# Attention block with a planned order: heads folded two at a time, normalisation on ScalarE, low halves on GpSimd, plan rules by stretches

### Which function is being tuned?

```python
xn = _layernorm(x, axis=-1)
# attention
q = einsum('bld,dhk->blhk', xn, Wq)
latent = einsum('bld,dc->blc', xn, Wkv_down)
k = einsum('blc,chk->blhk', latent, Wk_up)
v = einsum('blc,chk->blhk', latent, Wv_up)
attn = softmax(where(causal_mask, einsum('bqhd,bkhd->bhqk', q, k) / sqrt(64), neg_inf))
att = einsum('bqhd,hdo->bqo', einsum('bhqk,bkhd->bqhd', attn, v), Wout)
# the other branch
ffn = tanh(xn @ weight @ aux_weight1 @ aux_weight2 + bias)
out = x + att + ffn
```

### What was edited?

Four things. (1) The key weights of two heads are laid block-diagonally in a zeroed tile, so that one product of 128 rows folds two heads where two products of 64 rows did; the fold can start after part of the turned query weights is copied. The key weights are loaded and turned first. (2) The normalisation of the input, (x - mean) * rstd on VectorE, becomes x * rstd + (-mean * rstd) on ScalarE; one more small VectorE instruction makes the bias. In the opening, the other weights are turned before the latent product, and VectorE in place of ScalarE copies them. (3) The low half of each unit is subtracted on GpSimd. (4) The constants of the planning model (how many PV steps in a row, how far MAX leads, when late work goes first, assumed delays) are read from a table with a row for each 24 steps; no product of the body is added or removed.

```diff
-LN1_PARTS = 13
+LN0_PARTS, LN1_PARTS = 4, 14
...
-LATER = {"O": 600, "R": 300, "MT": 300, "Q": 300}
+LATER = {"MT": 300, "Q": 300}
-BATCH = 8
-SOON = 0
-LEAD = 14
+SEGMENT = 24
+RULES = [
+    (8, 14, 0, 1.5, 100, 600, 300),
+    (10, 13, 0, 2.5, 0, 1200, 0),
...
+    (8, 10, 0, 1.5, 100, 600, 300),
...
+    (10, 11, 0, 2.5, -300, 1200, 0),
...
+    (7, 12, 0, 1.5, 0, 1200, 0),
...
+    (8, 15, 0, 2.5, 100, 600, 300),
+]
+    def rule(self):
+        return RULES[min(self.n_st // (2 * SEGMENT), len(RULES) - 1)]
...
-                self.xn[key] = self.run("DVE", when, DVE_TIME[kind])
+                self.xn[key] = self.run("ACT", when, (760, 850))
...
-                self.normal[key] = self.run("DVE", when, DVE_TIME[kind])
+                self.normal[key] = self.run("POOL", when, (1300, 1350))
...
-        now = self.n_st / 2
+        now, lead, o_later = self.n_st / 2, self.rule()[1], self.rule()[5]
...
+            batch, _, self.soon, patience, slack = self.rule()[:5]
...
-            if n >= BATCH or (n and (ends or blocked) ):
+            if n >= batch or (n and (ends or blocked) ):
...
-            idle_act = self.free["ACT"] < now + 100
+            idle_act = self.free["ACT"] < now + slack
...
-            if late and (not st or step - late[1] > 1.5 or not idle_act):
+            if late and (not st or step - late[1] > patience or not idle_act):
...
-    plan += [("LN4", (0, k)) for k in range(2)] + [("W", "turn wq"), ("W", "turn wk")]
+    plan += [("LN4", (0, k)) for k in range(2)] + [("W", "turn wk"), ("W", "turn wq")]
...
-    plan += [*two_parts("Q", (0, 0)), ("QL", (0, 0)), *two_parts("Q", (0, 1)), ("KN", 0), ("QD", (0, 0))]
+    plan += [*two_parts("Q", (0, 0)), ("QL", (0, 0)), *two_parts("Q", (0, 1)), ("QD", (0, 0))]
-    plan += [("W", "turn others"), ("W", "fold aux"), *maxima[:2], ("QL", (0, 1)), ("QD", (0, 1)), maxima[2]]
-    plan += [("W", "fold wvo"), *maxima[3:6], ("W", "fold wff"), *maxima[6:]]
-    plan += [("Q0", (1, 0)), ("MT", 0), ("Q", (1, 0)), *two_parts("Q", (1, 1))]
+    plan += [("W", "turn others"), ("KN", 0), ("QL", (0, 1)), ("QD", (0, 1)), *maxima[:2]]
+    plan += [("W", "fold aux"), *maxima[2:5], ("W", "fold wvo"), *maxima[5:], ("W", "fold wff")]
+    plan += [("MT", 0), ("W", "split wvo"), *two_parts("Q", (1, 0)), *two_parts("Q", (1, 1))]
...
+            nc.gpsimd.memset(probs[:, 8, :], 0.0).then_inc(consts_made, 1)
...
-                pe.wait_ge(w_copied, 5)
                 c = int(what[-1])
-                for g in range(2):
-                    r = g * HD
-                    for j in range(HEADS // 2):
-                        last = nc.tensor.matmul(
-                            wq_banks[2 * c + g][:, j * LATENT:(j + 1) * LATENT],
-                            wqT[r:r + HD, j, c * P:(c + 1) * P], wkT[r:r + HD, j, :],
-                            start=True, stop=True)
-                    last.then_inc(w_full, 1)
+                for j in range(HEADS // 2):
+                    if c == 0 and j % 2 == 0:
+                        pe.wait_ge(w_copied, 3 + j // 2)
+                    last = nc.tensor.matmul(wq_banks[2 * c + j // 4][:, j % 4 * P:(j % 4 + 1) * P],
+                                            wqT[:, j, c * P:(c + 1) * P], wk_pairs[:, j, :],
+                                            start=True, stop=True)
+                    if j % 4 == 3:
+                        last.then_inc(w_full, 1)
...
+                elif kind == "LN4":
+                    b, k = key
+                    act.wait_ge(ln_chain, (b + 1) * (LN0_PARTS + LN1_PARTS))
+                    for i in (2 * k, 2 * k + 1):
+                        last = nc.scalar.activation(x_in[:, i, :], x_in[:, i, :], ACT.Identity,
+                                                    bias=ln[:, 3, i:i + 1], scale=ln[:, 1, i:i + 1])
+                    last.then_inc(xn_ready, 1)
...
-                    nc.vector.tensor_tensor(split_lo[:, slot, :], y[:, key % Y_SLOTS, :],
-                                            split_hi[:, slot, :].bitcast(F32),
-                                            ALU.subtract).then_inc(norm_lo, 1)
...
+                    nc.gpsimd.tensor_tensor(split_lo[:, slot, :], y[:, key % Y_SLOTS, :],
+                                            split_hi[:, slot, :].bitcast(F32),
+                                            ALU.subtract).then_inc(norm_lo, 1)
```

More of the change, by code:

```diff
@@ L102 @@
 LANDING = {"Q": 3500, "MT": 2300, "X": 7000, "XA": 5000, "RG": 3200, "RO": 2200, "RB": 4600}
-LATER = {"O": 600, "R": 300, "MT": 300, "Q": 300}
+LATER = {"MT": 300, "Q": 300}
 WIDTHS = {"PV": 32, "R": 32}
 INTO_PAIRS, INTO_QUADS, OUT_OF_TILES = 155, 100, 205
-BATCH = 8
-SOON = 0
 RING = 3
 F_AT = (1, 4, 8, 11, 15, 18, 29, 32)
-LEAD = 14
+SEGMENT = 24
+RULES = [
+    (8, 14, 0, 1.5, 100, 600, 300),
+    (10, 13, 0, 2.5, 0, 1200, 0),
+    (10, 13, 0, 2.5, 0, 1200, 0),
+    (8, 13, 0, 2.5, 0, 1200, 0),
+    (8, 14, 0, 1.5, 100, 600, 300),
+    (8, 10, 0, 1.5, 100, 600, 300),
+    (8, 10, 0, 1.5, 100, 600, 300),
+    (8, 10, 0, 1.5, 100, 2000, 300),
+    (10, 11, 0, 2.5, -300, 1200, 0),
+    (10, 11, 0, 2.5, -300, 1200, 0),
+    (10, 11, 0, 2.5, -300, 2000, 0),
+    (7, 12, 0, 1.5, 0, 1200, 0),
+    (8, 14, 0, 1.5, 100, 600, 300),
+    (8, 14, 0, 1.5, 100, 600, 300),
+    (8, 13, 0, 1.5, 100, 600, 300),
+    (10, 12, 0, 1.0, -300, 600, 0),
+    (10, 13, 0, 1.0, -300, 600, 0),
+    (10, 13, 0, 1.0, -300, 600, 0),
+    (8, 14, 0, 1.5, 100, 600, 300),
+    (7, 15, 0, 1.5, -300, 2000, 0),
+    (8, 14, 0, 1.5, 100, 600, 300),
+    (8, 15, 0, 2.5, 100, 600, 300),
+    (8, 15, 0, 2.5, 100, 600, 300),
+    (8, 15, 0, 2.5, 100, 600, 300),
+]
 class Order:
@@ L131, in __init__ @@
         self.max_at = list(itertools.accumulate([c[3] / (OCTET * P) for c in self.maxima],
-                                                initial=sum(block_of(u) + 1 for u in range(AHEAD)) - LEAD))
+                                                initial=sum(block_of(u) + 1 for u in range(AHEAD))))
         self.multiplied, self.down = {}, {(n, j) for n in range(2) for j in range(2)}
@@ L138, in __init__ @@
                   for n in range(BLOCKS)]
+        self.soon = 0
         self.xa_ready = {g: 0.0 for g in range(RING)}
@@ L262, in choices @@
                 if q is not None:
-                    out.append((max(q + LATER["Q"], self.earliest("MAX")), self.max_at[self.n_max], self.place_max))
+                    out.append((max(q + LATER["Q"], self.earliest("MAX")), self.max_at[self.n_max] - lead, self.place_max))
         if "P1" in self.open:
@@ L272, in choices @@
                 at, u = self.outs[0]
-                out.append((max(self.normal[u] + LATER["O"], bank), at, self.place_o))
+                out.append((max(self.normal[u] + o_later, bank), at, self.place_o))
             if self.n_f < len(self.f):
@@ L323, in place_st @@
         if g == 1 and s == block_of(u):
-            self.sums.append((self.masked[-1] + LATER["R"], u))
+            self.sums.append((self.masked[-1] + self.rule()[6], u))
     def place_max(self, ready):
@@ L430, in pv_batch @@
             u, s = self.steps[t]
-            if self.pv_ready(t) > at + SOON:
+            if self.pv_ready(t) > at + self.soon:
                 break
@@ L434, in pv_batch @@
                 fresh += 1
-                if sum(self.bank_free[b] <= at + SOON for b in HOMES["Y"]) < fresh:
+                if sum(self.bank_free[b] <= at + self.soon for b in HOMES["Y"]) < fresh:
                     break
@@ L460, in place_pvs @@
         self.n_pv += n
-        while self.sum_ready() <= self.free["PE"] + SOON:
+        while self.sum_ready() <= self.free["PE"] + self.soon:
             self.place_r(self.sum_ready())
@@ L497, in build @@
                 break
-            usable = [c for c in found if c[0] <= now + SOON]
+            usable = [c for c in found if c[0] <= now + self.soon]
             due = [c for c in usable if c[1] is not None and c[1] <= step]
             st = [c for c in usable if c[1] is None]
-            idle_act = self.free["ACT"] < now + 100
+            idle_act = self.free["ACT"] < now + slack
             late = max(due, key=lambda c: step - c[1], default=None)
-            if late and (not st or step - late[1] > 1.5 or not idle_act):
+            if late and (not st or step - late[1] > patience or not idle_act):
                 pick = late
@@ L546, in first_plan @@
         plan += [*two_parts("K", (0, side)), ("KL", (0, side))]
-    plan += [*two_parts("Q", (0, 0)), ("QL", (0, 0)), *two_parts("Q", (0, 1)), ("KN", 0), ("QD", (0, 0))]
+    plan += [*two_parts("Q", (0, 0)), ("QL", (0, 0)), *two_parts("Q", (0, 1)), ("QD", (0, 0))]
     maxima = [("MAX", c) for u in range(AHEAD) for c in max_chunks(u)]
-    plan += [("W", "turn others"), ("W", "fold aux"), *maxima[:2], ("QL", (0, 1)), ("QD", (0, 1)), maxima[2]]
-    plan += [("W", "fold wvo"), *maxima[3:6], ("W", "fold wff"), *maxima[6:]]
-    plan += [("Q0", (1, 0)), ("MT", 0), ("Q", (1, 0)), *two_parts("Q", (1, 1))]
```

(74 more changed lines are left out.)

### What did one profiled run look like?

How to read it: one execution, slowest core, us unless ns; L and a number is a source line. 1 busy time by engine, 2 the same in 40 slices (tenths; PEclk the granted TensorE clock), 3 DMA queues, 4 the chain that set the end, 5 groups by cost and what they waited for, 6 DMA issues and landing times.

```text
span 1975.7 us, 38820 instructions
## 1 busy us (share of the span) xinstructions
PE 1948.6 (99%) x13568; PEld 1322.7 (67%) x13568; DVE 1372.7 (69%) x3623; ACT 1148.9 (58%) x2203; POOL 1450.7 (73%) x1276
## 2 busy tenths in 40 slices
PE   9999999999999999999999999999999999999997
PEld 7666666667666666766666666766676766766754
DVE  4778666786577867677676875868667786676642
ACT  4565565565566665656565565555665655655652
POOL 0577678886877867877778876877768777787882
PEclk8999999999999999999999999999999999999999
DMA  3222121212222212122122222122221221212210
GB/s 111 71 66 57 47 61 47 80 52 52 55 60 76 63 42 60 52 80 53 44 62 62 71 61 52 45 62 67 60 70 48 75 51 47 66 49 55 60 42 20
DMA packets 117599, 116.50 MB, mean 59 GB/s; under 512 B 24092, under 2 KB 100764, under 8 KB 117404
## 3 DMA queue, kind: packets, MB, share of 16 engines
q1 hardware_dynamic: 117404, 114.02, 21.7%
HBM read 53.67 MB, written 8.91 MB: 32 GB/s over the span
## 4 chain that ended last, share of the span: by engine, by line
PE 89%; DVE 4%; issue 3%; ACT 2%; POOL 1%; DMA 1%; POOLq 0%; ACTq 0%; SPq 0%; DVEq 0%
PE ps L1044 23%; PE ps L969 21%; PE ps L1062 14%; PE ps L1026 13%; PE ps L1029 12%; PE ps L1089 3%; DVE split_lo L1339 2%; POOL p_sum L1464 1%; PE ps L1075 1%; PE ps L1121 1%; DMA q_hi<-q_hi 1%; ACT probs L1199 1%; PE ps L839 0%; ACT q_hi L1269 0%; PE ps L1002 0%
## 5 line engine op out<-in xcount | busy, mean ns | idle before, releaser
L1464 POOL TENSOR_TENSOR p_sum<-p_sum,probs 128x512 f32<-128x512 f32 x660 | 845.9, 1309 | 132.0 <-ACT probs L1199 130.7
L1199 ACT ACTIVATE probs<-ps 128x512 f32<-128x512 f32 x1152 | 662.9, 598 | 308.6 <-PE ps L1029 292.2
L1299 DVE CUSTOM_DVE_ANT_0 ps<-ps,causal 128x512 f32<-128x512 f32 (+4 forms) x1024 | 520.1, 527 | 228.8 <-PE ps L1062 221.8
L1044 PE MATMUL ps<-probs,latent 128*32 128x512 f32 x4608 | 516.2, 594 | 0.0
L1062 PE MATMUL ps<-k_hilo,q_hi 128*128 128x512 f32 (+4 forms) x1536 | 471.3, 356 | 3.7 <-DMA q_hi<-q_hi 1.7
L1026 PE MATMUL ps<-q_hi,k_hilo 128*128 128x512 f32 x1152 | 470.1, 408 | 4.9 <-DVE wff_lo L936 1.9
L1029 PE MATMUL ps<-q_lo,k_ones 65*128 65x512 f32 x1152 | 457.1, 397 | 0.0
L1304 DVE TENSOR_REDUCE maxima<-ps 128x1 f32<-128x512 f32 (+1 forms) x512 | 326.2, 637 | 165.0 <-PE ps L1062 161.4
L1464 POOL TENSOR_TENSOR p_sum<-probs 128x512 f32<-128x512 f32 x222 | 288.7, 1318 | 128.2 <-ACT probs L1199 122.9
L1044 PEld LDWEIGHTS ps<-probs,latent 128*32 128x32 f32 x4608 | 139.7, 110 | 316.9 <-issue 312.2
L1062 PEld LDWEIGHTS ps<-k_hilo,q_hi 128*128 128x128 f32 x1536 | 279.3, 189 | 100.2 <-issue 25.5
(11 more groups left out here) (108 smaller groups left out, 2270.8 us busy)
## 6 DMA issues: line engine op xcount, KB each, us to landing
q_hi<-q_hi SPq DMA_DIRECT2D x256, 128.0 KB, 2.4
norm<-recips SPq DMA_DIRECT2D x254, 128.0 KB, 3.0
q_lo<-q_lo SPq DMA_DIRECT2D x128, 128.0 KB, 2.4
x_in<-in_L_attn_x_bld SPq DMA_DIRECT2D x16, 512.0 KB, 5.0
acc<-in_L_attn_x_bld SPq DMA_DIRECT2D x32, 256.0 KB, 3.1
out_x<-acc SPq DMA_DIRECT2D x64, 128.0 KB, 1.7
q_lo<-rows SPq DMA_DIRECT2D x128, 4.0 KB
rows<-norm SPq DMA_DIRECT2D x127, 4.0 KB
```

What stands on the lines that cost most here:

```text
L1044: last = nc.tensor.matmul(y_bank[row:row + WIDTH, :], latent[par][:, key_block(unit, s), half:half + WIDTH], probs[:, t % PT_SLOTS, g * BA ...
L1199: nc.scalar.activation(probs[:, t % PT_SLOTS, g * BANK:(g + 1) * BANK], ps[:, bank_of[kind, key], :], ACT.Exp).then_inc(exp_done, 1)
L1299: nc.vector.tensor_tensor_reduce(bank, bank, causal[:, BANK - w:BANK], 1.0, LOWEST, ALU.add, ALU.max, maxima[:, unit % 4, h, 0:1]).then_in ...
L1464: nc.gpsimd.tensor_tensor(sums, other, probs[:, slot, part], ALU.add).then_inc(pool_done, 1)
```

### What were the times without the change?

| what | value |
|---|---|
| median of 3 runs | 1976.43 us (1972.88 to 1980.48) |
| the profiled execution | 1977.45 us, span 1975.7 us |
| TensorE products (PE) busy | 1948.6 us, 99% |
| GpSimd (POOL) busy | 1450.7 us, 73% |
| VectorE (DVE) busy | 1372.7 us, 69% |
| ScalarE (ACT) busy | 1148.9 us, 58% |
| chain that ended last | PE 89%, DVE 4%, issue 3%, ACT 2% |

### What happened to the run time?

The edit hardly moved the run time (-0.47%).

The changed kernel takes 1967.64 us (median of 20 runs, 1957.61 to 1978.03), the kernel before 1976.07 us in the runs beside it: ratio 0.9953 over all runs (0.9957 of the two medians), 95% interval 0.9935 to 0.9972, so 0.47% faster.

A forecast was written before the change was run, and what follows sets the result against it. The prediction took TensorE to set the pace, busy 398.38 of 400 us in the body. From 1976.4 us it took 3 (folding), 4 (other weights earlier) and 5 (rules), giving about 1964 us, range 1952 to 1976.

The forecast's parts named there:

- within 0.5%: Whole kernel: outcome within 0.5% of the time before, chance 0.37; faster by more had 0.53, slower 0.10.
- Folding two heads per product: Opening: 64 folding products become 16 of an estimated 2.2 us; up to 7.3 us leave, 3 us kept.
- ScalarE ahead of the folds: Opening: ScalarE normalises before its weight copies, folds wait for those copies; so only 3 of 7.3 us counted.
- Turning the other weights earlier: Opening, 20 to 60 us: turning before the latent product and VectorE copies close about 4 of TensorE's 6.3 idle us.
- The body's rules: Body: new plan rules regroup products without removing any; given 5 us, most of TensorE's visible waiting.
- visible waiting: Body: TensorE's time not busy, 1.6 us in 400, some 7 us over the 1,880 us body.
- The rival that was named: Body: GpSimd's tiles come late, TensorE waits some 0.15 us in 127 units, time near 1988 us; slower had 0.10.

### Why the forecast total was right and its terms were not

The forecast was 1964 us from 1976.4, within 1952 to 1976; measured were 1967.64 us, 0.47% faster, a hair inside the case "within 0.5%", to which the forecast had given 0.37 and not the largest chance. That the total came out is luck: the opening gave 10.7 us where 7 were forecast, and the body gave nothing where 5 were. The main cause of the outcome is the new opening: alone, with the old body, the kernel took 1964.9 us, 10.7 us less than before. The three changes of the body nearly cancel, taken one after the other: +25.7 us for the low halves on GpSimd (1990.7), -10.2 us for the later normalisations on ScalarE (1980.4), -12.8 us for the planning constants by stretches (1967.6), together +2.7 us, which is within the noise.

Folding two heads per product, given 3 us. Mis-sized. The forecast counted 64 products becoming 16, of an estimated 2.2 us in all; the trace shows 32 entries where it showed 64 (the 16 are calls in the code, with two entries each), and they took 2.18 and 3.11 us. Its yardstick, eight transposes in 1.09 us, had run at the full clock, and it took most of the saving away again. With the 64 products of 64 rows, and their one wait for all copies, put back into the new opening the kernel took 1977.0 us, 12.1 us more, and the first score product came 8.5 us later. What the forecast left out is that the granted clock was low around them: at 0.50, the lower level, from 20 to 35 us with the old products, against 0.66 for 5 us and 1.00 after that with the new ones, so that the 24 products behind the folding take 4.21 us in place of 6.95.

ScalarE ahead of the folds, the reason for that deduction. Right in kind. In the changed kernel TensorE waits 3.1 us for the normalised input, but only 0.6 us for the copies of the weights, which the forecast named. With the old products in the new opening the next stage began 5.8 us later than before (30.2 against 24.4 us), 1.6 us of which is the first folding block running slower (4.96 against 3.32 us). With the new products it begins at 24.4 us, as before the change: up to there, the new folding only pays for the later input.

Turning the other weights earlier, given 4 us. Low by half, as far as it can be told apart. From the last query product of the first pair to the first score product it is 15.7 us now (30.0 to 45.7) and was 23.6 us (31.5 to 55.2): 8 of the 9.5 us by which the first score product comes earlier. Part of it is again the clock, 0.50 from 35 to 40 us before and 1.00 now; the new order was not run by itself. The terms do not add up one by one: without the new folding, the rest of the opening won nothing (1977.0 us, against 1975.6 for the kernel before).

The body's rules, given 5 us. This step failed. The forecast argued that VectorE was not the limit, that moving work off it would change nothing, and that new rules could win no more than the visible waiting of TensorE. But the move of the low halves made the body 25.7 us slower, and much of the cost lies on VectorE: with GpSimd's pauses shorter (80.6 us idle ahead of its adds in place of 132.0), small VectorE instructions of the normalisation wait for it, up to 7.42 us for 128x8 elements, the maxima queue behind them, and TensorE runs out of banks. With these instructions replaced by one-input ones (the later batches normalised with the first batch's values) the changed kernel fell from 1967.6 to 1952.5 us, and the one with the old planning constants from 1980.4 to 1967.2 us, 13.2 us where both moves had cost 15.5. These instructions had waited before the change already (65.7 us in all, against 81.1 after it and 91.0 with the old constants), so that their cost came with the moves is likely but not shown. The rival that was named, GpSimd's own results coming late, had the right size for the move alone (1988 us forecast; 1990.7 measured), but no run shows its mechanism: in that run TensorE waited 14.5 us for VectorE's maxima ahead of one group of products, and 3.1 us for GpSimd's low halves.

Nor was the visible waiting a bound. TensorE's busy time in 1800 us of the body differs by 1.7 us between old and new planning constants, but 12548 products ended in place of 12472, and 12652 without the small instructions.

Why the clock was low from 10 us on with the old products stays open, as does how much the small instructions cost with the low halves on VectorE: that was not run. That the three groups of runs, 9 us apart, are executions with none, one and two of the long stalls is inferred: the profiled execution, of the middle group, has one (6.66 us of waiting, then some 5 us of products at the lower clock, which is an estimated 2.5 us more), the mean granted clock falls from group to group (0.997 to 1.000, 0.995 to 0.997, 0.993 to 0.995), and without the small instructions all runs lie within 3 us.

### What carries over to other kernels?

Before work moves to an engine with time to spare, ask which small instructions of another engine wait for that engine's pauses, and what stands behind them in the order: 127 subtractions moved to GpSimd, which was 73% busy, cost 25.7 us. Judge a stretch bound by one engine by the work that it finished there (count of products), since 1.7 us of busy time here stood for 76 products, some 11 us of work. In an opening with a low clock a product saved can be worth more than its length (12.1 us here, where the folding itself shrank from 11.2 to 5.3 us): price it at the clock of that stretch, and then what starts after it.

### What did the runs show of the hardware?

A VectorE instruction with two inputs in on-chip memory waits for GpSimd, and not always for one instruction of it: the 7.42 us ended 0.01 us after the last of eight GpSimd instructions (one under way, seven behind it) that ran one after the other. In the changed kernel 61 of the small instructions of batches 1 to 7 took over 0.3 us, and each of them ended within 0.04 us of the end of a GpSimd instruction: 50 at the first such end, 11 after two to eight. The Trainium skill ("SBUF — State Buffer", Who interferes with whom) says that such an instruction contends with a GpSimd one that reads the same memory, and that one with at most one such input, outside the fast two-port modes, does not. The trace agrees: in the run that put it in place of the small instructions the aggregating instruction took 146 to 184 ns wherever it stood, and in the changed kernel the 128x8 instructions with two inputs took 154 to 7423 ns. The page has the loser blocked for the whole of one instruction, which here would be some 1.3 us; the longest measured wait is over five times that, and the measurement decides. A one-input instruction waited as well, the scalar addition on 128x8 float elements (2916 ns in the median, 6318 at most; in six of the seven batches after the opening it ended with the third to the seventh GpSimd instruction); whether it ran in such a fast mode no run shows.

Waiting behind GpSimd was there before the change, too: the low halves on VectorE took 679 ns at best and 1348 ns on average, 8.1 us at most, without TensorE waiting longer than 3.9 us for one. So the length of a wait does not say what it costs. In the one long stall of the changed kernel, what stood behind it in VectorE's order, the maxima, did.
